# Two graph-attention layers: normal and beta of the first and last items in one GpSimd slot, and the x halves of two late layer-1 items first in theirs

**Trace summary.** How to read it: one execution, slowest core, us unless ns; L and a number is a source line. 1 busy time by engine, 2 the same in 40 slices (tenths; PEclk the granted TensorE clock), 3 DMA queues, 4 the chain that set the end, 5 groups by cost and what they waited for, 6 DMA issues and landing times.

```text
span 420.4 us, 9314 instructions
## 1 busy us (share of the span) xinstructions
PE 405.7 (97%) x2626; PEld 368.1 (88%) x2626; DVE 353.1 (84%) x1164; ACT 326.7 (78%) x963; POOL 300.5 (71%) x320
## 2 busy tenths in 40 slices
PE   7999999999999999999999999999999999998991
PEld 5898998989999999999999999999999999987881
DVE  0478799898898888989888898988889888888686
ACT  3568787888889888887988888888888788878673
POOL 3534666778878777878777778877777887775453
PEclk9999999999999999999999999999999999999998
DMA  8955103243334444333444443334444333210012
GB/s 258 326 167 153 50 27 127 75 150 101 125 104 149 125 150 150 125 106 97 145 125 150 150 141 96 110 127 126 148 150 145 117 108 108 77 52 27 1 51 75
DMA packets 55384, 50.37 MB, mean 120 GB/s; under 512 B 3136, under 2 KB 52032, under 8 KB 55360
## 3 DMA queue, kind: packets, MB, share of 16 engines
q1 hardware_dynamic: 55360, 50.08, 37.6%
HBM read 34.87 MB, written 15.20 MB: 119 GB/s over the span
## 4 chain that ended last, share of the span: by engine, by line
PE 85%; DVE 6%; ACT 2%; issue 2%; POOL 2%; DMA 1%; SPq 1%; POOLq 0%; DVEq 0%; ACTq 0%
PE ps_sv L379 39%; PE ps_h L331 20%; PE ps_o L331 10%; PE ps_xt L331 8%; PE ps_pt L320 6%; DVE centred L563 1%; DMA xt_in<-in_x_t_dram 1%; DVE y L605 1%; POOL x_mid L705 1%; DVE ps_sv L589 1%; DVE blocks L647 1%; ACT normal L504 1%; PE ps_xt L320 1%; POOL xt_lo L685 1%; ACT square L474 1%
## 5 line engine op out<-in xcount | busy, mean ns | idle before, releaser
L379 PE MATMUL ps_sv<-hc_hi,xt_lo 128*128 128x512 f32 x256 | 105.1, 411 | 0.1
L490 ACT ACTIVATE prob<-ps_sv,neg_max 128x256 f32<-128x256 f32 x128 | 60.8, 475 | 52.6 <-DVE neg_max L589 51.2
L379 PE MATMUL ps_sv<-hc_hi,xt_hi 128*128 128x512 f32 x256 | 100.8, 394 | 0.0
L379 PE MATMUL ps_sv<-hc_lo,xt_hi 128*128 128x512 f32 x256 | 100.6, 393 | 0.0
L331 PE MATMUL ps_h<-xt_hi,a_lo 128*128 128x256 f32 x252 | 72.7, 289 | 1.7 <-POOL xt_lo L685 1.1
L331 PE MATMUL ps_h<-xt_lo,a_hi 128*128 128x256 f32 x252 | 71.2, 282 | 0.0
L331 PE MATMUL ps_h<-xt_hi,a_hi 128*128 128x256 f32 x252 | 71.1, 282 | 0.0
L705 POOL TENSOR_TENSOR x_mid<-normal,beta 128x512 f32<-128x512 f32 x32 | 41.2, 1288 | 38.7 <-ACT normal L504 38.7
L543 DVE TENSOR_TENSOR v_lo<-ps_sv,v_hi 128x512 fp32r<-128x512 f32 x64 | 44.2, 690 | 21.0 <-ACT v_hi L495 21.0
L504 ACT ACTIVATE normal<-centred,rstd 128x256 f32<-128x256 f32 x124 | 56.7, 511 | 5.0 <-issue 4.4
L379 PEld LDWEIGHTS ps_sv<-hc_hi,xt_hi 128*128 128x128 f32 x256 | 48.0, 188 | 10.3
(11 more groups left out here) (92 smaller groups left out, 1137.4 us busy)
## 6 DMA issues: line engine op xcount, KB each, us to landing
xt_in<-in_x_t_dram SPq DMA_DIRECT2D x32, 256.0 KB, 3.8
adj_in<-in_adj_dram SPq DMA_DIRECT2D x32, 256.0 KB, 4.9
x_in<-in_x_dram SPq DMA_DIRECT2D x32, 256.0 KB, 4.7
out_dram<-x_out SPq DMA_DIRECT2D x30, 256.0 KB, 4.6
bounce<-blocks SPq DMA_DIRECT2D x26, 256.0 KB, 2.0
xt_mid<-bounce SPq DMA_DIRECT2D x26, 256.0 KB, 2.8
w_WqT<-in_L_WqT_dram SPq DMA_DIRECT2D x2, 256.0 KB, 4.4
w_WkT<-in_L_WkT_dram SPq DMA_DIRECT2D x2, 256.0 KB, 4.7
```

Source lines behind the costliest of these rows:

```text
L379: last = nc.tensor.matmul(ps_sv[it.n2][:, c, :, :], u[:, f, rows], w[:, f, :, :], start=(i == 0), stop=(i == len(terms) - 1))
L490: last = nc.scalar.activation(prob[:, c, :], ps_sv[it.n2][:, c, 0, :], ACT.Exp, scale=-1.0, bias=neg_max[it.n2][:, c:c + 1], accum_out=row ...
```

**Timings so far.**

- time, median of 3 runs: 422.33 us (422.28 to 422.73)
- profiled execution, its own time: 422.51 us
- its span: 420.4 us
- TensorE matmul busy: 405.7 us (97%)
- VectorE busy: 353.1 us (84%)
- ScalarE busy: 326.7 us (78%)
- GpSimd busy: 300.5 us (71%)
- granted TensorE clock, mean: 0.995
- chain that ended last, by engine: PE 85%, DVE 6%, ACT 2%, POOL 2%, issue 2%

**Reference program.**

```python
Q, K, V = x @ Wq, x @ Wk, x @ Wv
sc = where(adj == 0, -inf, einsum('bld,bmd->blm', Q, K) / sqrt(256))
sc = where(all_masked_row, 0.0, sc)
out = einsum('blm,bmd->bld', softmax(sc, axis=-1), V)
y = x + out @ Wo + bo
x = (y - mean(y)) * rsqrt(var(y) + 1e-5) * gamma + beta
```

**Patch.**

`IN_PLACE` begins at item 7 instead of 8, so item 7 too keeps its y in PSUM, in ps_xt. ScalarE computes normal only for items in `IN_PLACE` (7 to 55). For items 0 to 6 and 56 to 61 GpSimd computes normal itself, in slot k right after rstd, and adds beta directly behind it, where it was first in the next slot. For items 59 and 60 (layer 1 of graphs 27 and 28, both turned) xt_hi comes first in ScalarE's slots 57 and 58 instead of behind square, and xt_lo comes ahead of var_eps in GpSimd's instead of behind rstd. Items 62 and 63 are finished on VectorE as before.

```diff
--- before.py
+++ after.py
@@ -77,7 +77,8 @@
     DRAIN = 2
     QUADS, QUAD = 4, 32
     TURNED = range(3, B - 3)
-    IN_PLACE = range(8, 56)
+    IN_PLACE = range(7, 56)
+    EARLY = POS[0, B - 2]
     UNTURNED = [k for k, (layer, b) in enumerate(ORDER) if layer == 1 and b not in TURNED]
     SCALE = -1.0 / float(D) ** 0.5
     ROOT_D = float(D) ** 0.5
@@ -459,7 +460,7 @@
 
             def slot(k, turn):
                 it, before, after, later, old, added = (item(k + d, turn) for d in (0, -1, 1, 2, -2, -4))
-                if later is not None and later.layer == 0:
+                if later is not None and (later.layer == 0 or later.turned and k >= EARLY):
                     high_half_of_x(later)
                 if after is not None:
                     high_half_of_h(after, k + 1)
@@ -475,7 +476,7 @@
                                                     bias=neg_mean[old.n2][:, c:c + 1],
                                                     accum_out=square_sum[old.n2][:, c:c + 1])
                     last.then_inc(square_done, 1)
-                if later is not None and later.layer == 1:
+                if later is not None and later.layer == 1 and not (later.turned and k >= EARLY):
                     high_half_of_x(later)
                 if k == 2:
                     split_a(1)
@@ -494,7 +495,7 @@
                             last.then_inc(prob_done, 1)
                         last = nc.scalar.activation(v_hi[it.n2][:, c, :], ps_sv[it.n2][:, c, 1, :], ACT.Copy)
                     last.then_inc(v_hi_done, 1)
-                if old is not None and k - 2 < ITEMS - 2:
+                if k - 2 in IN_PLACE:
 
                     wait_items(act, rstd_done, old)
                     wait_items(act, centred_done, old)
@@ -693,23 +694,27 @@
             scale_gamma(0)
             pool.wait_ge(consts_done, 2)
 
+            def add_beta(it, k, turn):
+
+                wait_items(pool, normal_done, it)
+                if it.layer == 0:
+
+                    if ORDER[k][1] >= 4:
+                        wait_items(pool, xt_lo_done, item(POS[1, ORDER[k][1] - 4], turn))
+                    nc.gpsimd.tensor_tensor(x_mid[it.b4][:], normal[it.n2][:], per_row(beta[0]),
+                                            ALU.add).then_inc(mid_done, 1)
+                else:
+                    if not isinstance(it.b, int) or it.b > 0:
+                        pool.wait_ge(stored, it.b * DMA)
+                    nc.gpsimd.tensor_tensor(x_out[:], normal[it.n2][:], per_row(beta[1]),
+                                            ALU.add).then_inc(out_done, 1)
+
             def slot(k, turn):
                 it, later, old, mid = (item(k + d, turn) for d in (0, 2, -2, -3))
-                if mid is not None and k - 3 < ITEMS - 2:
-
-                    wait_items(pool, normal_done, mid)
-                    if mid.layer == 0:
-
-                        if ORDER[k - 3][1] >= 4:
-                            wait_items(pool, xt_lo_done, item(POS[1, ORDER[k - 3][1] - 4], turn))
-                        nc.gpsimd.tensor_tensor(x_mid[mid.b4][:], normal[mid.n2][:], per_row(beta[0]),
-                                                ALU.add).then_inc(mid_done, 1)
-                    else:
-                        if not isinstance(mid.b, int) or mid.b > 0:
-                            pool.wait_ge(stored, mid.b * DMA)
-                        nc.gpsimd.tensor_tensor(x_out[:], normal[mid.n2][:], per_row(beta[1]),
-                                                ALU.add).then_inc(out_done, 1)
-                if later is not None and later.layer == 0:
+                if k - 3 in IN_PLACE:
+                    add_beta(mid, k - 3, turn)
+                early = later is not None and (later.layer == 0 or later.turned and k >= EARLY)
+                if early:
                     if k + 1 in UNTURNED:
                         wait_items(pool, xt_lo_done, later, lag=1)
                     low_half_of_x(later)
@@ -721,8 +726,16 @@
                     wait_items(pool, var_done, old)
                     nc.gpsimd.tensor_tensor(rstd[old.n2][:], var_eps[old.n2][:], minus_half[:],
                                             ALU.pow).then_inc(rstd_done, 1)
-                if later is not None and later.turned and later.layer == 1:
+                if later is not None and later.turned and not early:
                     low_half_of_x(later)
+                if old is not None and k - 2 not in IN_PLACE and k - 2 < ITEMS - 2:
+
+                    wait_items(pool, rstd_done, old)
+                    wait_items(pool, centred_done, old)
+                    nc.gpsimd.tensor_tensor(normal[old.n2][:], centred[old.n2][:],
+                                            rstd[old.n2][:].unsqueeze(2).to_broadcast([P, LC, D]),
+                                            ALU.mult).then_inc(normal_done, 1)
+                    add_beta(old, k - 2, turn)
                 if it is not None:
 
                     if it.layer == 0:
```

**Outcome.** The kernel now needs 0.76% less time.

| | before | after |
|---|---|---|
| time, median | 422.73 us (422.28 to 423.83, 5 runs) | 419.69 us (418.96 to 420.15, 5 runs) |
| ratio to before | | 0.9924 (0.9911 to 0.9937) |
| profiled execution, its time and its span | 422.51, 420.4 us | 419.73, 417.9 us |
| TensorE busy | 405.7 us | 405.2 us |
| ScalarE busy | 326.7 us | 316.4 us |

What follows compares the result with a forecast made beforehand. TensorE, busy 97% of the span, bounds the kernel. Waits of 1.6 + 0.5 + 0.3 = 2.4 us go, 0.3 is taken back for queueing: 422.3 - 2.1 = 420.2 us, range 418.9 to 421.9.

Steps and rivals of the forecast that it cites:

- both waits for x_mid would go: Last 65 us, items 57 and 58: x_mid ends near 385.7 and 391.8, removing TensorE's two waits, 1.6 us.
- xt_lo first: Item 59: xt_lo put ahead of var_eps, where GpSimd idled 1.75 us, takes away TensorE's 0.5 us wait.
- The late sum: Last 65 us: TensorE's waits for x_mid, 1.6 us, and for xt_lo, 0.5 us, both go.
- The start, 0.3 us: First items: TensorE's wait for x_mid, 0.3 us, counted as gain.
- No gain in the drain: Drain: last pt_hi held about 0.5 us by normal, not counted; x_bias ends near 413.5, last y starts at 413.8 anyway.
- 0.3 us off for queueing on GpSimd: GpSimd's queue: 0.3 us taken back, with about 5 us of work in slots of 4.7 to 6.1 us.
- The strongest way to a slower kernel: Near both ends: GpSimd waits for late centred, its later work slips a microsecond, TensorE waits; 423.5 us; slower 0.10.

Runs made afterwards that it cites:

- the early x halves alone: Kernel before with only xt_hi and xt_lo of items 59 and 60 put first in slots 57 and 58; 421.45 us, ratio 0.9977.

**Why the prediction was right, and which terms it mis-sized.**

The forecast was 420.2 us, the measured median 419.69. The forecast counts from 422.3 us for the kernel before; beside the change that kernel took 422.73, so a gain of 2.1 us was forecast and 3.0 were measured. The main cause: TensorE bounds this kernel, and near the end it waited for the x_mid of two items, because their normal stood at the end of ScalarE's slot and their beta at the head of GpSimd's next. The change makes these two x_mid 2.6 and 3.6 us earlier, of which the early x halves alone account for 0.8, and TensorE's two waits, 1.6 us before, are zero. The proof is the changed kernel with GpSimd's normal of these two items held back to where ScalarE's had stood: the waits come back with 1.9 us, 2.36 of the 2.81 us gained at the late end are lost, and the time is 421.82 us. With these two items changed alone, and the early x halves, the time is 419.64 us, against 419.69 for the whole change.

The steps, one by one:

- That both waits for x_mid would go: right. The forecast had x_mid end at 385.7 and 391.8; it ends at 384.4 and 390.5. GpSimd's normal took 1.04 us where 1.3 were assumed, and the slots before had already moved forward by 0.7 us.
- That xt_lo first would take away the 0.5 us wait of one projection: right, and the early x halves are worth more. Alone they bring 1.16 us at the late end, 421.45 us against 422.64.
- The late sum, 1.6 + 0.5 = 2.1 us: too small; measured 2.81. This is the term that was mis-sized. The list of waits counts from the end of the last matmul to the start of the next, and a pause costs more than that. In the chain of waits, twelve matmuls of a projection take 1.70 us behind a wait and 1.44 behind other matmuls, four transposes 0.66 against 0.44. Only 0.10 and 0.06 us of this are the group itself, which in the timeline takes 1.70 against 1.60 and 0.66 against 0.60 from its own start. The rest is overlap: without a pause the group's record starts some 0.16 us before that of the matmul ahead ends. The three waits, 0.46, 1.20 and 0.35 us in the timeline, cost 0.26, 0.22 and 0.23 us more than that; with 0.09 us at item 59, where no wait is listed, the sum is 2.81. The rows behind this list show two of the three.
- The start, 0.3 us: TensorE gained more, 0.57 us, at the scores of item 4, a listed wait of 0.35 us and again 0.2 on top, and lost 0.45 by those of item 9. GpSimd's xt_lo of item 9 came 0.96 us later than before, ran beside VectorE's mask, and the mask took 1.30 us instead of 0.42. From there the delay goes through prob and v_hi, v_lo, blocks, y, square, rstd and xt_lo of item 10 to TensorE. With xt_lo held back behind the mask the mask takes 0.42 us again and the scores of item 9 come 0.83 us sooner.
- No gain in the drain, and 0.3 us off for queueing on GpSimd: right in kind. The last pt_lo does start sooner, 2.56 us behind the end of the last scores instead of 2.87, but the last y starts 5.80 us behind them instead of 5.52. With normal of all items but 57 and 58 left on ScalarE it is 5.53 again. The 0.3 us taken off stand against 0.45 lost in slot 9 and 0.2 in the drain.
- The strongest way to a slower kernel, GpSimd waiting in order for centred and passing it on to TensorE: this did happen, but at one place near the start and small. GpSimd waits for centred, 9.6 us over seven items. In slot 6 it waits 1.80 us, normal, beta and x_bias come behind that, and the next xt_lo starts at 61.86 instead of 60.90 us, though TensorE is 0.35 us ahead of the kernel before. That xt_lo is the one that held the mask, so the slip reached TensorE by way of VectorE, as the 0.45 us in slot 9. The forecast named the slip, and gave a slower kernel a chance of 0.10; it took back most of what the start had gained.

GpSimd's xt_lo of item 9 in the kernel before, then its queue up to it in the change:

```profile
60.90 1.30 POOL L688 TENSOR_TENSOR xt_lo<-xt_in,xt_hi 128x512 fp32r<-128x512 f32 x1
```

```profile
58.23 1.04 POOL L735 TENSOR_TENSOR normal<-centred,rstd 128x512 f32<-128x512 f32 x1 [1.80 <-DVE centred L564]
59.35 1.29 POOL L704 TENSOR_TENSOR x_mid<-normal,beta 128x512 f32<-128x512 f32 x1
60.61 1.29 POOL L747 TENSOR_TENSOR x_bias<-x_mid,bo 128x512 f32<-128x512 f32 x1
61.86 1.29 POOL L689 TENSOR_TENSOR xt_lo<-xt_in,xt_hi 128x512 fp32r<-128x512 f32 x1
```

The groups behind a wait, in the chain of waits (start us, us, what), first the kernel before:

```profile
371.08 1.70 PE ps_h L331 x12
...
387.07 0.66 PE ps_xt L320 x4
```

```profile
370.74 1.44 PE ps_h L332 x12
...
385.18 0.44 PE ps_xt L321 x4
```

And GpSimd's waits for centred in the change (us, times, longest):

```profile
POOL normal L735 <- DVE centred L564: 9.6, 7, 1.9
```

The 0.2 us of the drain are VectorE held beside GpSimd too. First the kernel before, then the change; centred of item 62, the operation ahead of the last y:

```profile
412.97 0.88 DVE L563 SCALAR_TENSOR_TENSOR centred<-y,neg_mean,gamma 128x256 f32<-128x256 f32 x2
413.77 0.48 DVE L605 SCALAR_TENSOR_TENSOR y<-ps_h,row_inv,x_bias 128x256 f32<-128x256 f32 x1
```

```profile
409.96 1.46 DVE L564 SCALAR_TENSOR_TENSOR centred<-y,neg_mean,gamma 128x256 f32<-128x256 f32 x2
411.35 0.47 DVE L606 SCALAR_TENSOR_TENSOR y<-ps_h,row_inv,x_bias 128x256 f32<-128x256 f32 x1
```

```profile
409.46 1.29 POOL L747 TENSOR_TENSOR x_bias<-x_mid,bo 128x512 f32<-128x512 f32 x1
```

The last row is GpSimd's x_bias of the last item in the change. It ends at 410.75, which is 5.2 us behind the last scores, as the forecast had it (5.25), and the second half of centred starts 0.2 us behind that; in the kernel before x_bias ended 2.5 us behind them. But for gaps of 0.15 us and less, the chain of waits from 402.4 to 410.8 now runs over GpSimd alone.

What stays open: 0.3 us of the gain lie outside the span. Time less span is 1.75 to 1.83 us for every kernel in which GpSimd computes a normal, be it of two items or thirteen, and 2.06 to 2.18 us for the kernel before and for the early x halves alone. No run here tests the cause. The remaining difference between 2.5 us in the profiled spans and 3.0 in the medians of the times is that and the scatter of the runs of before.

**What to carry to other kernels.**

When one engine bounds the kernel, list its waits, not the others' load: here three waits, listed with 2.1 us, were nearly all of the gain, and freeing an engine by 10 us was none. In this kernel each wait of TensorE was worth 0.2 us more than its entry. Before an operation of GpSimd is moved in its queue, look at where what stands behind it ends up, and what VectorE does there, above all at its operations on two tiles of SBUF and its fast copies, and let the shorter one go first. That last advice rests on one place, the mask, and one run.

**What the runs showed of the hardware.**

VectorE and GpSimd hold each other up. The mask (one SBUF input of int32, bf16 out) took 0.42 us as the median of 32 and 1.30 beside a GpSimd operation that had begun before it, and centred with y in SBUF took 0.88 us for two alone and 1.83 and 1.46 beside x_bias, where its first half lasted until x_bias was over, and 2.47 beside xt_lo and x_bias in turn. The Trainium skill says this on the page "SBUF — State Buffer", section "Who interferes with whom": a VectorE instruction with two SBUF inputs contends with a GpSimd instruction that reads SBUF, and in VectorE's two-port modes, which `tensor_scalar` can enter, whichever issues first holds the shared ports for the whole instruction. The trace agrees in both cases: each time the held operation of VectorE ended about 0.3 us behind the GpSimd operation that had begun before it, and with the GpSimd operation held back the mask took 0.42 us again.

GpSimd's multiply of 128x512 by rstd, one value for each row, took 1.04 us in all 13 cases, and its add of beta on the same shape 1.29.

Time outside the span differed by 0.3 us between kernels that differ in a few instructions, with no overlap between the 35 runs of the kernel before and of the early x halves alone (2.06 to 2.18 us) and the 30 of the others (1.75 to 1.83).
